# Dealing out the quantization of the weights in pieces, one after each score chunk

## The diff under test

Three things change. The rounding of a tile is split in two halves of 512 columns, each with its three instructions (scale and round on VectorE, subtract on ScalarE, clip on VectorE). These six instructions and the transpose with its store become seven pieces that are put into the program one at a time; a load is a piece of its own too, where before a unit was a whole tile's work and the load of the tile after the next. And one piece is put in after every score chunk of a head, while nothing is put in between heads any more; what is left follows behind the last head, as before.

```diff
-            t1 = prog.add("vector", lambda v: v.tensor_scalar(
-                qsc[:, 0:wdt], wstage[:, slot, 0:wdt], ginv[:, gc:gc + 1],
-                MAGIC, ALU.mult, ALU.add), [st["ld"], qstate["g1"],
-                                            qstate["qsc_free"]])
...
+        hw2 = wdt // 2
+
+        def m_t1(hf):
+            def go():
+                slot = st["slot"]
+                a = hf * hw2
+                st["t1%d" % hf] = prog.add("vector", lambda v, a=a, slot=slot:
+                                           v.tensor_scalar(
+                    qsc[:, a:a + hw2], wstage[:, slot, a:a + hw2],
+                    ginv[:, gc:gc + 1],
+                    MAGIC, ALU.mult, ALU.add), [st["ld"], qstate["g1"],
+                                                qstate["qsc_free"][hf]])
+            return go
...
+        def m_out():
+            def go():
+                slot = st["slot"]
+                nsub = wdt // 128
+                tdt = prog.dma("sync", lambda y, nsub=nsub, wdt=wdt:
+                               y.dma_start_transpose(
+                    wtout[:, 0:nsub, :], wqbf[:, 0, 0:wdt]),
+                    [st["t30"], st["t31"], qstate["wto"][0]])
+                qstate["wqbf_free"] = tdt
...
+        return [m_t1(0), m_t2(0), m_t3(0), m_t1(1), m_t2(1), m_t3(1), m_out()]
...
-    def _unit(k):
-        def go():
-            if k - 2 >= 0:
-                _stages[k - 2][1]()
-            if k < NQS and _stages[k][0] is not None:
-                _stages[k][0]()
-        return go
-    quant_ops = [_unit(k) for k in range(NQS + 2)]
+    quant_ops = []
+    for k in range(NQS + 2):
+        if k - 2 >= 0:
+            quant_ops.extend(_stages[k - 2][1])
+        if k < NQS and _stages[k][0] is not None:
+            quant_ops.append(_stages[k][0])
...
                 emit_score_chunk(hd, c)
                 if c < pNC:
                     emit_av_chunk(prev_hd, c)
+                run_quant(1)
...
-            run_quant(1 if si < len(steps_next) else qper + 1)
```

More of the change, by code:

```diff
@@ L420, in build_program @@
                   pabs_done=[], g1=None, wto=[None], wqbf_free=None,
-                  qsc_free=None, w1qt_done=[], w2qt_done=[])
+                  qsc_free=[None, None], w1qt_done=[], w2qt_done=[])
     def quant_load(kind, idx, st):
@@ L516, in quant_pass2c @@
-        return go
+        if kind == "w1":
+            wdt, gc = D, 0
+        else:
+            wdt, gc = PW, 1
+        hw2 = wdt // 2
[10 more added lines that the diff above has]
+            return go
@@ new lines, in m_t2, with m_t3, go @@
+        def m_t2(hf):
+            def go():
+                slot = st["slot"]
+                a = hf * hw2
+                t2 = prog.add("scalar", lambda s, a=a, slot=slot: s.add(
+                    wstage[:, slot, a:a + hw2], qsc[:, a:a + hw2],
+                    magc[:, 0:1]),
+                    [st["t1%d" % hf], t_mag])
+                qstate["qsc_free"][hf] = t2
+                st["t2%d" % hf] = t2
+            return go
+        def m_t3(hf):
+            def go():
+                slot = st["slot"]
+                a = hf * hw2
+                st["t3%d" % hf] = prog.add("vector", lambda v, a=a, slot=slot:
+                                           v.tensor_scalar(
+                    wqbf[:, 0, a:a + hw2], wstage[:, slot, a:a + hw2],
+                    1.0, -1.0,
+                    ALU.min, ALU.max), [st["t2%d" % hf], qstate["wqbf_free"]])
+            return go
@@ new lines, in m_out, with go @@
+        def m_out():
+            def go():
+                slot = st["slot"]
+                nsub = wdt // 128
[4 more added lines that the diff above has]
+                qstate["wqbf_free"] = tdt
+                if kind == "w1":
+                    dst = w1qt_rw[:, :, idx * 128:(idx + 1) * 128]
+                else:
+                    dd, q = divmod(idx, NQ2)
+                    dst = w2qt_wr[:, q, :, dd * 128:(dd + 1) * 128]
+                tst = prog.dma("gpsimd", lambda g, dst=dst, nsub=nsub:
+                               g.dma_start(out=dst, in_=wtout[:, 0:nsub, :]),
+                               [tdt])
+                qstate["wto"][0] = tst
+                qstate["wst"][st["slot"]] = [st["t30"], st["t31"]]
+                (qstate["w1qt_done"] if kind == "w1" else
+                 qstate["w2qt_done"]).append(tst)
+            return go
@@ L521, in build_program @@
             st = {}
-            _stages.append((quant_load(kind, i, st), quant_abs(kind, i, st)))
-    _stages.append((None, quant_gamma()))
+            _stages.append((quant_load(kind, i, st), [quant_abs(kind, i, st)]))
+    _stages.append((None, [quant_gamma()]))
     for kind, n in (("w1", NF), ("w2", W2ST)):
```

## The program it belongs to

```python
def _quantize(W):
    gamma = jnp.mean(jnp.abs(W))
    return jnp.clip(jnp.round(W / (gamma + EPS)), -1.0, 1.0)
xn = _layernorm(x, axis=-1)
# attention: 16 heads of 64, one shared k and v, 2 null keys, causal with a free prefix of 64
sim = jnp.einsum('bhid,bjd->bhij', q, k) * SCALE
attn = jax.nn.softmax(where(causal_mask, neg, sim), axis=-1)
attn_out = einsum(attn, v) @ Wout
# feed-forward: W1 is 4096 x 1024, W2 is 1024 x 4096
h = jax.nn.relu(jnp.einsum('bsd,fd->bsf', xn, _quantize(W1)) + b1)
out = x + attn_out + jnp.einsum('bsf,df->bsd', h, _quantize(W2)) + b2
```

## The kernel as it stood

| what | value |
|---|---|
| time before, median of 2 runs (2387.97 to 2389.62) | 2388.8 us |
| the profiled execution: its time / its span | 2393.66 us / 2392.1 us |
| spans of the 8 cores | 2356.2 to 2392.1 us |
| busy: TensorE, VectorE, ScalarE, GpSimd | 1586.4, 451.5, 647.2, 153.0 us |
| chain that ended last: TensorE / DMA / VectorE / ScalarE | 50% / 28% / 9% / 4% |

### Profiler output for the unedited kernel

How to read it: one execution, slowest core, us unless ns; L and a number is a source line. 1 busy time by engine, 2 the same in 40 slices (tenths; PEclk the granted TensorE clock), 3 DMA queues, 4 the chain that set the end, 5 groups by cost and what they waited for, 6 DMA issues and landing times.

```text
span 2392.1 us, 20354 instructions; the slowest of 8 cores (2356.2 to 2392.1 us)
## 1 busy us (share of the span) xinstructions
PE 1586.4 (66%) x5609; PEld 580.5 (24%) x5609; DVE 451.5 (19%) x1488; ACT 647.2 (27%) x1251; POOL 153.0 (6%) x201
## 2 busy tenths in 40 slices
PE   0232567678878635343454479981989899898896
PEld 0110222122222211011111123331434333343342
DVE  1545433422332211111111110000001001001000
ACT  0000223333334423333343356660120120120120
POOL 2000000000000011111111110000000000000000
PEclk9666655565666656555555578895896996997998
DMA  4221222411133344444444330007112312312213
GB/s 100 51 61 47 73 69 81 135 52 58 42 110 106 106 115 106 122 110 106 105 110 101 101 80 1 1 3 205 45 60 64 106 54 70 105 46 79 88 49 123
DMA packets 184270, 194.22 MB, mean 81 GB/s; under 512 B 114142, under 2 KB 152288, under 8 KB 183136
## 3 DMA queue, kind: packets, MB, share of 16 engines
q10 hardware_dynamic: 42624, 97.14, 13.4%
q1 hardware_dynamic: 126240, 51.40, 8.9%
q0 software_dynamic: 15296, 44.38, 6.4%
HBM read 139.26 MB, written 29.49 MB: 71 GB/s over the span
## 4 chain that ended last, share of the span: by engine, by line
PE 50%; DMA 28%; DVE 9%; issue 6%; ACT 4%; ACTq 1%; POOL 1%; DVEq 0%; SPq 0%; POOLq 0%
PE psim L1098 9%; DMA wtout<-wqbf 7%; PE pav L869 7%; PE pwork L835 6%; PE psim L788 5%; PE psim L1122 5%; PE pwork L1122 5%; DMA w2qt<-wtout 4%; DMA w1qt<-wtout 3%; PE psim L1013 3%; DMA ktok<-kvT_sb 3%; DMA xbufB<-x 2%; DMA xnTg<-xnt 2%; DVE pabs L445 2%; DMA wstage<-W 2%
## 5 line engine op out<-in xcount | busy, mean ns | idle before, releaser
L788 PE MATMUL psim<-qhatT,khsT 64*128 64x512 bf16 (+3 forms) x515 | 226.7, 440 | 322.2 <-ACT attnT L801 320.2
L801 ACT ACTIVATE attnT<-psim,negC 128x512 bf16<-128x512 f32 (+3 forms) x515 | 299.2, 630 | 340.6 <-DVE pabs L445 118.2
L869 PE MATMUL pav<-attnT,v_sb 128*64 128x512 bf16 (+3 forms) x640 | 292.9, 462 | 12.0 <-DVE outunT L887 12.0
L1113 ACT ACTIVATE h1full<-psim,b_sb 128x512 bf16<-128x512 f32 x128 | 86.6, 686 | 632.1 <-PE psim L1098 562.5
L1098 PE MATMUL psim<-xnTg,W1B 128*128 128x512 bf16 x1024 | 240.6, 379 | 16.4 <-ACT h1full L1113 16.4
L835 PE MATMUL pwork<-attnT,dind 128*2 128x512 bf16 (+3 forms) x640 | 194.6, 473 | 0.0
L1122 PE MATMUL psim<-w2ring,h1full 128*128 128x512 bf16 x512 | 170.5, 418 | 5.6 <-DMA w2ring<-w2qt 5.5
L1122 PE MATMUL pwork<-w2ring,h1full 128*128 128x512 bf16 x512 | 170.5, 418 | 0.0
L788 PEld LDWEIGHTS psim<-qhatT,khsT 64*128 64x128 bf16 x515 | 49.5, 96 | 470.5 <-issue 467.2
L1098 PEld LDWEIGHTS psim<-xnTg,W1B 128*128 128x128 bf16 x1024 | 99.0, 98 | 140.0 <-issue 22.9
L494 ACT ACTIVATE wstage<-qsc,magc 128x1024 f32<-128x1024 f32 x64 | 73.3, 1146 | 219.7 <-DVE qsc L490 219.6
(11 more groups left out here) (141 smaller groups left out, 1272.0 us busy)
## 6 DMA issues: line engine op xcount, KB each, us to landing
wstage<-W ACTq DMA_DIRECT2D x128, 512.0 KB, 3.7
w2ring<-w2qt SPq DMA_DIRECT2D x32, 512.0 KB, 3.5
w2ring<-w2qt ACTq DMA_DIRECT2D x32, 512.0 KB, 3.4
xbufA<-x POOLq DMA_DIRECT2D x16, 512.0 KB, 4.7
w1qt<-wtout POOLq DMA_DIRECT2D x32, 256.0 KB, 4.7
w2qt<-wtout POOLq DMA_DIRECT2D x32, 256.0 KB, 4.9
xbufB<-x POOLq DMA_DIRECT2D x32, 256.0 KB, 4.2
wstage<-Wq ACTq DMA_DIRECT2D x8, 512.0 KB, 4.2
```

Source lines behind the costliest of these rows:

```text
L788: cc=cc, po=po: tt.matmul(ring_ap2(slot, 0, 128, 0, w), khsT[po:po + 64, c * 128:(c + 1) * 128], qhatT[po:po + 64, bp, cc, j0 * 128:j0 * 1 ...
L801: ts_=ts_: s.activation(attnT[:, ts_, c, j0 * 128:j0 * 128 + w], ring_ap2(slot, 0, 128, 0, w), AF.Exp, bias=negC[:, 0:1]),
L869: w=w: t.matmul(pav[po:po + 64, j0 * 128:j0 * 128 + w], v_sb[:, c, :], attnT[:, ts_, c, j0 * 128:j0 * 128 + w], start=(c == 0), stop=False ...
L1113: s.activation(h1full[:, fc, 0:TW], PM1[rot][:, 0:TW], AF.Relu, bias=b1_sb[:, fc:fc + 1]),
```

## A guess before measuring

The prediction took a chain of transfers (rounded tile, transpose, store, next tile) to bound the kernel in the second weight pass's lump; 2389 - 350 + 30 - 20 = 2049, so 2050 us, range 2000 to 2120.

## Measured

Run time went down by 14.4%.

| | before | after |
|---|---|---|
| median time of the slowest core | 2392.45 us | 2047.86 us |
| ratio, 95% interval | | 0.8557 [0.8532, 0.8582] |
| span of the profiled core | 2392.1 us | 2046.4 us |
| TensorE busy, share of the span | 1586.4 us, 66% | 1564.6 us, 76% |
| VectorE / ScalarE busy | 451.5 / 647.2 us | 468.7 / 650.0 us |

What follows compares the result with a forecast made beforehand.

Steps and rivals of the forecast that it cites:

- The chain of transpose and store bounds the lump: In the second weight pass, rounded tile, transpose, store and next tile form the limiting chain: 9.7 us a tile over 620 us.
- About 350 us go in blocks three and four: The 620 us stretch of bunched weight tiles shrinks to its 808 matmuls, taken as 270 us, so 350 us go.
- Eight chunks cover one tile's chain of 8.4 us: In attention, eight score chunks hold about 26 large matmuls, some 8 to 9 us, hiding a tile's 8.43 us of transfers.
- 30 us for new hand-overs: In the second weight pass, dealing out 64 tiles costs half a microsecond each, an estimated 30 us given back.
- 20 us from spreading the loads of the first pass: In the first weight pass, loads that are spread out gain an estimated 20 us.
- The last store stays beneath attention work: At the end of the second weight pass, the last store follows the last chunk but is hidden by remaining attention work.
- The way it could have been slower, each tile holding the exponentials for its transfer wait: In the second weight pass, 64 unshared waits of 7.08 us, 453 us, give about 2520 us; chance of slower 0.03.

## Review

### Why the prediction was right

The forecast was 2050 us (range 2000 to 2120), the time 2047.86 us. **Main cause: the second weight pass stood in one lump whose tiles waited for each other's transfers, and ScalarE, which takes its instructions in order, kept the exponentials behind that wait, so TensorE stood idle for about 329 of the lump's 620 us, 324 of them waiting for exponentials. Dealt out in separate pieces between the score chunks, the same tiles wait beneath matmuls: over the pass TensorE is busy 608 of 645 us and waits 20.3 us for exponentials.**

That the sum came within 3 us is partly luck. For blocks three and four it had 350 us less 30 for hand-overs, and they gave 348 with the hand-overs in it; the 20 us from the first pass did not show. The first miss takes 28 us off the time, the second adds 26 us, and they nearly cancel.

- *The chain of transpose and store bounds the lump.* Right. With two buffers for the rounded and two for the transposed tiles, and the order left alone, the lump went from 610.5 to 423.2 us and the kernel from 2379.5 to 2188.7 us (both with plain copies for the transposes). Plain copies alone moved the time by 0.7%, so the transpose is not special. The two buffers do not recover all of it: 139 of 422 us in the lump are still idle on TensorE, nearly all behind exponentials.
- *About 350 us go in blocks three and four.* Right in sum: 289.2 us in the third query block and 58.8 us in the fourth. The 808 matmuls of the lump were priced at 270 us between bounds of 243 and 297; at the changed kernel's rate (607.93 us for 1944, at a granted clock of 0.75 against 0.58) they would take 253 us.
- *Eight chunks cover one tile's chain of 8.4 us.* Right: the transposes of two tiles now start 10.0 us apart (629.2 us for 63 steps). VectorE still waits 163.5 us for transposes, but of this little reaches TensorE.
- *30 us for new hand-overs.* Of the right size for the waits: 37 of 645 us are idle, and 12 us would be at the 98% seen without weight work, so about 25 us. But the prediction saw the pieces as a cost only, and that is the step that missed. With plain copies for the transposes, changing only the number of tiles per head gave 126 us (2379.5 to 2253.6); putting the same whole tiles between the chunks, one every eight, gave another 136 (to 2117.7); setting the pieces of a tile apart gave another 109 (to 2008.6). In this order of steps pace is a third of the gain, the place between the chunks another third, and setting the pieces apart the rest; this last step also moves ScalarE's instruction to another chunk of the head, and no run separates the two. Halving the instructions gave nothing: at full width and set apart the kernel took 1987.5 us. Half-width pieces left in the lump were not measured.
- *20 us from spreading the loads of the first pass.* Not seen. ScalarE's waits for the sums of absolute values fell from 152.5 to 66.4 us, yet the 16th pair of heads ended 6.5 us later than before (737.6 against 731.1 us). Part of the second pass runs before that point now, so what the spreading gave alone was not separated.
- *The last store stays beneath attention work.* In effect right: it is issued at 1268.1 us, 2.3 us after the last pair of heads is copied out, and the time from there to the end is 780.6 us against 784.7.
- *The way it could have been slower, each tile holding the exponentials for its transfer wait.* The forecast of this rival was 64 waits of 7.08 us, 453 us. In the changed kernel VectorE has 31 waits for a transpose, 163.5 us, but ScalarE, which had 219.6 us of waits at the subtraction in the lump, has 55.0 us there, and TensorE loses 20.3 us. Where tiles stand back to back the wait does get through: with the tiles paced and left behind the heads, VectorE waited 24 times for the copy of the tile just before (108.6 us) and TensorE 25 times for exponentials (125.9 us, up to 7.3 us).

The Trainium skill, page "Perfetto Trace Analysis", section "Optimization Strategy", says that a kernel whose most-contended engine changes over time may gain from interleaving those regimes. The trace agrees: transfers bounded the lump and TensorE what came behind it, and mixed they keep TensorE 94% busy. The same skill's "Trainium Kernel Development and Optimization", section "Best Practices", advises double buffering to overlap DMA with compute; here it alone gave 191 us, about half of what the order gave (371 us).

### What to carry to other kernels

When a side stream with its own chain of transfers rides on an in-order engine that also feeds the bottleneck, count its work per unit of main work: deal it out so that the main work between two tiles (10.0 us here) is longer than the chain (8.4 us), between pieces of the main work, and not all steps of a tile in one place. A lump shows in the profile as a long wait of the bottleneck for an engine that itself waits for the side stream; a second buffer is the quick remedy. Here it gave 191 us, more than a better pace behind the heads alone (126 us), less than pace and place together (262 us) or with the pieces set apart (371 us); a second buffer on top of these was not measured. Narrower instructions were not needed for it.

### What the runs showed of the hardware

Short waits of TensorE seem to cost more than their length. In the kernel with one whole tile after one chunk of eight, the third query block alternates: where a rounding falls just ahead of a head's end, TensorE waits, and where it does not, it runs through. This is the timeline of TensorE and of that rounding over three heads (start, us, instruction, [idle before, releaser]); the 12 denominator matmuls of a head are one row, `pav` is a single matmul of 512 columns.

```profile
906.25 4.08 PE L876 MATMUL pwork<-attnT,dind 128*2 128x512 bf16 x12
910.57 0.40 PE L921 MATMUL pav<-attnTn,vnull 2*64 2x512 bf16 x1
...
919.09 1.19 ACT L505 ACTIVATE wstage<-qsc,magc 128x1024 f32<-128x1024 f32 x1
919.39 0.21 PE L859 MATMUL psim<-qhatT,nkhsT 64*2 64x128 bf16 x1 [0.26 <-ACT attnT L842]
920.79 0.26 PE L859 MATMUL psim<-qhatT,nkhsT 64*2 64x128 bf16 x1 [1.19 <-ACT attnT L842]
920.98 4.64 PE L876 MATMUL pwork<-attnT,dind 128*2 128x512 bf16 x12
...
926.06 0.63 PE L921 MATMUL pav<-attnTn,vnull 2*64 2x512 bf16 x1
...
940.39 4.08 PE L876 MATMUL pwork<-attnT,dind 128*2 128x512 bf16 x12
944.70 0.40 PE L921 MATMUL pav<-attnTn,vnull 2*64 2x512 bf16 x1
```

Behind waits of 0.26 and 1.19 us the denominator matmuls take 4.64 us and a matmul of 512 columns 0.63 us, and such matmuls stay slow until the denominators of the next head, behind which they take 0.40 us again. These are the two levels of the clock, 1.2 and 2.4 GHz, changing from head to head (the granted clock is 1.00 from 910.5 to 919 us and 0.50 from 926 to 940 us); ahead of each fall from 880 to 960 us stands such a pair of waits. The kernel with full-width pieces set apart shows the pair at 829 to 831 us, and there too the granted clock falls, from 1.00 (815 to 829 us) to 0.50 (834.5 to 848 us). From 620 to 1200 us the kernel with whole tiles waits some 44 us for exponentials and the one with half-width pieces some 20 us, and over the whole kernel the matmuls of the first take 79 us more. That the waits bring the fall is read from the order of the rows; no run isolated it. It stays open why the kernel with full-width pieces set apart, which waits about 0.8 us at the end of a head from 1000 to 1100 us, held a clock of 0.93 over that stretch.
